# Per-sequence weights gathered by indirect DMAs from GpSimd instead of plain DMAs at register-held categories

**Profile.** The page is one execution under the profiler, slowest core; times in us unless marked ns, Lnnn a source line. Parts: engine busy times, 40 slices in busy tenths (PEclk is TensorE's granted clock), DMA queues, the critical chain, the costliest instruction groups (busy, mean ns, idle before and its releaser), DMA issues.

```text
span 250.7 us, 4594 instructions
## 1 busy us (share of the span) xinstructions
PE 237.7 (95%) x1350; PEld 181.9 (73%) x1350; DVE 177.7 (71%) x614; ACT 53.3 (21%) x137; POOL 28.3 (11%) x42
## 2 busy tenths in 40 slices
PE   3668999999999999999999999999999999999994
PEld 2345778777777887777788777777877777788783
DVE  0149987776688777667877766787777668876795
ACT  3253212122121221212212121121212212121100
POOL 1025111110011111001111110111111001111100
PEclk9999999999999999999999999999999999999999
DMA  3898543342344333333443333344343323000001
GB/s 101 278 312 282 169 127 105 107 117 93 91 124 126 114 100 118 97 103 104 126 127 106 106 88 112 99 126 128 107 103 114 98 71 99 24 22 5 19 23 39
DMA packets 28938, 27.61 MB, mean 110 GB/s; under 512 B 2250, under 2 KB 28914, under 8 KB 28914
## 3 DMA queue, kind: packets, MB, share of 16 engines
q1 hardware_dynamic: 28802, 27.27, 36.4%
q10 hardware_dynamic: 112, 0.05, 0.1%
HBM read 23.12 MB, written 4.19 MB: 109 GB/s over the span
## 4 chain that ended last, share of the span: by engine, by line
PE 92%; DVE 3%; DMA 2%; SPq 1%; issue 1%; ACT 1%; DVEq 0%
PE ps_exp L460 72%; PE ps_cond L431 13%; PE ps_back L441 3%; PE ps_turn L418 3%; DMA x_sb<-x_dram 1%; DVE we_lo L367 1%; DVE topf L316 1%; DVE acc L360 1%; DVE second L322 1%; DMA cats<-cat_dram 0%; SPq L139 0%; SPq L140 0%; ACT we_hi L251 0%; ACT h_tok L230 0%; ACT x_turn L224 0%
## 5 line engine op out<-in xcount | busy, mean ns | idle before, releaser
L460 PE MATMUL ps_exp<-we_hi,h_hi 128*128 128x512 f32 (+2 forms) x320 | 120.4, 376 | 2.8 <-DVE we_lo L367 2.1
L460 PE MATMUL ps_exp<-we_lo,h_hi 128*128 128x512 f32 (+2 forms) x320 | 111.9, 350 | 0.0
L460 PE MATMUL ps_exp<-we_hi,h_lo 128*128 128x512 f32 (+2 forms) x320 | 111.5, 348 | 0.0
L360 DVE SCALAR_TENSOR_TENSOR acc<-ps_exp,wt,acc 128x256 f32<-128x256 f32 x224 | 107.1, 478 | 5.0 <-PE ps_exp L460 0.2
L460 PEld LDWEIGHTS ps_exp<-we_hi,h_hi 128*128 128x128 f32 x320 | 60.5, 189 | 19.4 <-DVE acc L360 11.2
L460 PEld LDWEIGHTS ps_exp<-we_hi,h_lo 128*128 128x128 f32 x320 | 60.4, 189 | 8.4
L460 PEld LDWEIGHTS ps_exp<-we_lo,h_hi 128*128 128x128 f32 x320 | 60.6, 189 | 4.2
L299 DVE TENSOR_TENSOR h_f<-ps_back,bias_t 128x256 f32<-128x256 f32 x32 | 13.6, 425 | 55.5 <-PE ps_back L441 55.5
L197 POOL TENSOR_TENSOR h_lo<-h_f,h_hi 128x256 fp32r<-128x256 f32 x32 | 23.7, 742 | 203.5 <-ACT h_hi L238 203.5
L431 PE MATMUL ps_cond<-w_sb,x_turn 128*64 128x256 f32 x256 | 36.5, 408 | 0.0
L431 PEld LDWEIGHTS ps_cond<-w_sb,x_turn 128*64 128x64 f32 x256 | 16.1, 141 | 16.6 <-issue 12.3
(11 more groups left out here) (30 smaller groups left out, 63.2 us busy)
## 6 DMA issues: line engine op xcount, KB each, us to landing
w_sb<-W_dram SPq DMA_DIRECT2D x64, 256.0 KB, 2.9
x_sb<-x_dram SPq DMA_DIRECT2D x32, 128.0 KB, 2.3
out_dram<-acc SPq DMA_DIRECT2D x32, 128.0 KB, 1.7
we_f<-We_dram SPq DMA_DIRECT2D x8, 256.0 KB, 4.5
bias_sb<-bias_dram ACTq DMA_DIRECT2D x1, 32.0 KB
cats_all<-cat_dram ACTq DMA_DIRECT2D x1, 8.0 KB
cats<-cat_dram SPq DMA_DIRECT2D x1, 0.2 KB
gate_sb<-gate_dram ACTq DMA_DIRECT2D x1, 8.0 KB
```

What stands on the lines that cost most here:

```text
L360: nc.vector.scalar_tensor_tensor(out=acc[:, j, e % 2, :], in0=ps_exp[bank][:, at:at + D], scalar=wt[:, j, e:e + 1], in1=before, op0=ALU.mu ...
L460: last = nc.tensor.matmul(ps_exp[bank][:, 0:width], h[:, j, k, :], w[:, k, cols], start=(n == 1), stop=(n == 3 * K))
```

**Starting point.**

| | before |
|---|---|
| median of 3 runs | 253.45 us (252.69 to 253.55) |
| profiled execution: own time | 252.46 us |
| its span | 250.7 us |
| TensorE (PE) busy | 237.7 us, 95% |
| VectorE (DVE) busy | 177.7 us, 71% |
| ScalarE (ACT) busy | 53.3 us, 21% |
| GpSimd (POOL) busy | 28.3 us, 11% |
| share of PE in the chain that ended last | 92% |
| granted TensorE clock | 1.00 |
| DMA moved | 27.61 MB, mean 110 GB/s |

**Task.**

```python
# x (64, 64, 256) f32, cat (64,) int32 in 0..30, W (32, 256, 256), b (32, 256)
# gate_w (8, 256), We (8, 256, 256)
h = jnp.einsum('bti,bio->bto', x, W[cat]) + b[cat][:, None, :]
logits = jnp.einsum('btd,ed->bte', h, gate_w)
top_val, top_idx = jax.lax.top_k(logits, 2)
top_w = jax.nn.softmax(top_val, axis=-1)
y_all = jnp.einsum('btd,edm->btem', h, We)
out = x + jnp.sum(jnp.take_along_axis(y_all, top_idx[..., None], axis=2) * top_w[..., None], axis=2)
```

**Modification.** The categories are broadcast to all 128 partitions instead of 32. VectorE works out row numbers, category x 256 + k x 128 + partition, as floats and turns them into integers; `row_ok` tells that they are there. GpSimd loads W by indirect DMAs, each of which fetches 128 rows of 256 floats, one per partition, at the row numbers in one column of `row`: four for each tile (two sequences, two halves k) in place of two plain DMAs of SyncE. GpSimd issues the first sixteen ahead of its first h_low, and then four behind each h_low. SyncE no longer reads categories into registers or issues W loads, and its We loads wait for `row_ok`. The low parts of We groups 2 and 4 move from GpSimd to VectorE, behind the first choice of experts. Matmuls are as they were.

```diff
--- before.py
+++ after.py
@@ -46,10 +46,11 @@
 
         ident = sb("ident", [P, P])
         iota_e = sb("iota_e", [P, E])
-        iota_c = sb("iota_c", [C, 1])
-        cats = sb("cats", [1, B], I32)
-        cats_all = sb("cats_all", [C, B], I32)
-        cats_f = sb("cats_f", [C, B])
+        iota_p = sb("iota_p", [P, 1])
+        cats_all = sb("cats_all", [P, B], I32)
+        cats_f = sb("cats_f", [P, B])
+        row_f = sb("row_f", [P, K, B])
+        row = sb("row", [P, K, B], I32)
         onehot_c = sb("onehot_c", [C, B])
         bias_sb = sb("bias_sb", [C, D])
         bias_t = sb("bias_t", [P, K, B])
@@ -84,7 +85,8 @@
         ps_back = pb("ps_back", [P, K, P])
         ps_exp = [pb(f"ps_exp{j}", [P, 512]) for j in range(BANKS)]
 
-        cats_in = sem("cats_in")
+        rowf_ok = sem("rowf_ok")
+        row_ok = sem("row_ok")
         small_in = sem("small_in")
         x_in = [sem(f"x_in{j}") for j in range(XRING)]
         w_in = [[sem(f"w_in{j}_{b}") for b in range(BT)] for j in range(RING)]
@@ -127,48 +129,32 @@
             return (u // XRING + 1) * 16
 
         def in_w(u):
-            return (u // RING + 1) * 16
+            return (u // RING + 1) * 16 * K
 
         @block.sync
         def _(sp):
             def load_x(u):
                 sp.dma_start(x_sb[:, u % XRING, :], x_t[u]).then_inc(x_in[u % XRING], 16)
 
-            def load_w(u):
-                for b in range(BT):
-                    c = sp.value_load(cats[0:1, u * BT + b:u * BT + b + 1], min_val=0, max_val=C - 1)
-                    sp.dma_start(w_sb[:, u % RING, b], W[bass.ds(c, 1)].rearrange("a (k p) o -> p (a k) o", p=P)
-                                 ).then_inc(w_in[u % RING][b], 16)
-
             def load_we(n):
                 for e in EXPERTS[n]:
                     sp.dma_start(we_f[:, :, e * D:(e + 1) * D], We[e].rearrange("(k p) m -> p k m", p=P)
                                  ).then_inc(we_in[n], 16)
 
-            sp.dma_start(cats[:], cat.rearrange("(a b) -> a b", a=1)).then_inc(cats_in, 16)
             load_x(0)
-            sp.wait_ge(cats_in, 16)
-            load_w(0)
             load_x(1)
-            load_w(1)
+            load_x(2)
+
+            sp.wait_ge(row_ok, 1)
             load_we(0)
-            load_x(2)
             load_we(1)
-            load_w(2)
+            load_x(3)
             load_we(2)
-            load_x(3)
             load_we(3)
             load_we(4)
-            load_w(3)
             for u in range(4, XRING):
                 load_x(u)
-            for u in range(2):
-                sp.wait_ge(conded, u + 1)
-                load_w(u + RING)
             for u in range(TILES):
-                if u + 2 + RING < TILES:
-                    sp.wait_ge(conded, u + 3)
-                    load_w(u + 2 + RING)
                 sp.wait_ge(added, (u + 1) * E)
                 sp.dma_start(out_t[u], acc[:, u % RING, 1, :]).then_inc(stored[u % RING], 16)
                 if u + XRING < TILES:
@@ -182,11 +168,21 @@
             nc.gpsimd.memset(ident[:], 0.0).then_inc(filled, 1)
             nc.gpsimd.iota(iota_e[:], pattern=[[1, E]], base=0, channel_multiplier=0,
                            allow_small_or_imprecise_dtypes=True).then_inc(filled, 1)
-            nc.gpsimd.iota(iota_c[:], pattern=[[0, 1]], base=0, channel_multiplier=1,
+            nc.gpsimd.iota(iota_p[:], pattern=[[0, 1]], base=0, channel_multiplier=1,
                            allow_small_or_imprecise_dtypes=True).then_inc(filled, 1)
             pool.wait_ge(filled, 3)
             nc.gpsimd.affine_select(out=ident[:], in_=ident[:], compare_op=ALU.not_equal, fill=1.0, base=0,
                                     pattern=[[-1, P]], channel_multiplier=1).then_inc(ident_ok, 1)
+
+            def load_w(u):
+
+                for b in range(BT):
+                    for k in range(K):
+                        col = u * BT + b
+                        pool.indirect_dma_start(
+                            w_sb[:, u % RING, b, k], None, W.rearrange("c i o -> (c i) o"),
+                            bass.IndirectOffsetOnAxis(ap=row[:, k, col:col + 1], axis=0)
+                            ).then_inc(w_in[u % RING][b], 16)
 
             def h_low(u):
                 j = u % RING
@@ -204,16 +200,18 @@
                                         we_hi[:, :, E + cols.start:E + cols.stop].bitcast(F32),
                                         ALU.subtract).then_inc(welo_ok[n], 1)
 
-            h_low(0)
-            we_low(2)
-            h_low(1)
-            we_low(4)
-            for u in range(2, TILES):
+            pool.wait_ge(row_ok, 1)
+            for u in range(RING):
+                load_w(u)
+            for u in range(TILES):
                 h_low(u)
+                if u + RING < TILES:
+                    pool.wait_ge(conded, u + 1)
+                    load_w(u + RING)
 
         @block.scalar
         def _(act):
-            act.dma_start(cats_all[:], cat.partition_broadcast(C)).then_inc(small_in, 16)
+            act.dma_start(cats_all[:], cat.partition_broadcast(P)).then_inc(small_in, 16)
             act.dma_start(bias_sb[:], bias).then_inc(small_in, 16)
             act.dma_start(gate_sb[:], gate).then_inc(small_in, 16)
 
@@ -287,7 +285,13 @@
             nc.vector.tensor_copy(cats_f[:], cats_all[:]).then_inc(catsf_ok, 1)
             dve.wait_ge(catsf_ok, 1)
             dve.wait_ge(filled, 3)
-            nc.vector.tensor_scalar(onehot_c[:], cats_f[:], iota_c[:, 0:1], None, ALU.is_equal).then_inc(onehot_ok, 1)
+            nc.vector.tensor_scalar(row_f[:, 0], cats_f[:], float(D), iota_p[:, 0:1], ALU.mult, ALU.add).then_inc(rowf_ok, 1)
+            dve.wait_ge(rowf_ok, 1)
+            for k in range(1, K):
+                nc.vector.tensor_scalar_add(row_f[:, k], row_f[:, 0], float(k * P)).then_inc(rowf_ok, 1)
+            dve.wait_ge(rowf_ok, K)
+            nc.vector.tensor_copy(row[:], row_f[:]).then_inc(row_ok, 1)
+            nc.vector.tensor_scalar(onehot_c[:], cats_f[0:C, :], iota_p[0:C, 0:1], None, ALU.is_equal).then_inc(onehot_ok, 1)
 
             def cond_sum(u):
                 j = u % RING
@@ -379,7 +383,9 @@
             top_experts(0)
             top_as_float(0)
             one_hots(0)
+            we_low(2)
             we_low(3)
+            we_low(4)
             denominator(0)
             hot_sum(0)
             inverse(0)
```

**Estimate beforehand.** TensorE was taken to set the steady pace, unchanged, so the loss lies in the start: +8.7 - 3 + 1 + 1.5, about +8 us, giving 261.5 us, range 257 to 271.

**After the run.** New time over old: 1.0405, so slower.

| | before | after |
|---|---|---|
| median | 253.07 us (252.35 to 253.55, 4 runs) | 263.29 us (262.86 to 263.5, 4 runs) |
| ratio, 95% interval | | 1.0405, 1.0374 to 1.0437 |
| profiled execution: own time, span | 252.46 us, 250.7 us | 263.41 us, 261.6 us |

What follows compares the result with a forecast made beforehand.

Steps and rivals of the forecast that it cites:

- sum of 8.2 us: At the start: +8.7 for the late first expert matmul, - 3 of returned waits, + 1 for VectorE, + 1.5 for TensorE.
- The steady part keeps its pace: Steady part: TensorE stays the pace-setter at about 7.1 us per tile if one indirect load takes under 1.6 us.
- The price of one indirect load: GpSimd's issuing at the start: 1.1 us assumed per load, putting the last of sixteen issues near 22.5 us.
- two bounds: Limits around the load's assumed price: SyncE's 0.8 us per load and 1.6 us from GpSimd's free steady time.
- When the first load can be issued: At the start: row numbers exist about 1 us after the small loads land at 3.78 us; GpSimd then issues.
- What comes back: After the first expert matmul, 8.7 us late: 3 us of waits returned, less costs on VectorE and TensorE.
- old waits for we_lo: Early expert matmuls, 14.61 to 23.35 us: some 5.5 us of work stretched by waits, so about 3 us come back.
- we_lo on VectorE: At the start: VectorE has all of we_lo 2 to 4 behind the first gate result, costing about 1 us.
- slow TensorE: First expert matmuls: TensorE, idle before, starts slower, costing another 1 to 2 us.
- The strongest counter-case: At the start: 0.4 us per indirect load keeps h_lo(0) at 12 us, giving 253.5 us; chance 0.04 within 0.5%.
- The other worry: Issuing may hold up VectorE's casts and small operations; beyond its slack, about a quarter of the time, every tile slows.

**Why the prediction was right, and where its terms were off.**

**The outcome and its cause.** The forecast was 261.5 us, some 8 us slower, all of it at the start. The kernel took 263.29 us against 253.07 us, 10.2 us slower. The main cause is that GpSimd issues sixteen indirect loads in front of its first subtraction, h_lo(0) (the low part of h for tile 0), without which no expert matmul can start. Each holds it for 0.95 us and the next begins 0.30 us later, so they last from 6.01 to 25.87 us. The proof is a pair of runs with W loaded by plain DMAs. With indirect loads of 64-byte rows, which nobody used, left in GpSimd's list the kernel took 262.63 us; without them it took 252.68 us. And with only W of the first four tiles loaded by plain DMAs, the other 112 indirect loads untouched, it took 252.40 us against 252.62 us for the kernel before, measured beside it. The forecast's sum of 8.2 us came out near the measured time in part because two errors ran against each other: it had the first expert matmul 4.4 us too early, and it gave back 1.3 us too little after it.

**The steady part keeps its pace: right.** The prediction asked that four loads fit into about 6.4 us of free GpSimd time per tile. They take 4 x 1.25 = 5.0 us. From 100 to 150 us GpSimd was busy for 31.17 us instead of 4.93, and TensorE was busy for all 50.

**The price of one indirect load: too low.** It was put at 1.1 us, between two bounds. It was 1.25 us, so sixteen took 19.9 us and not 17.6: 2.3 us of the 4.4. The Trainium skill, "Perfetto Trace Analysis", section "DMA Instruction — SWDGE (GPSIMD)", says that the profiled end of such an instruction is the moment its last descriptor has been generated, not that of the data. The traces fit that: the bar was 0.95 us long for 128 rows of 1,024 bytes and of 64 bytes alike, while W's rows took 2.8 us from issue to landing in the median, and up to 6.9 us in the crowded start.

**When the first load can be issued: too early.** The prediction took the time at which the small loads landed before, 3.78 us, and added 1 us. They landed at 4.72 us, the row numbers took 1.0 us on VectorE, and the first load began at 6.01 us: 1.2 us more. What moved the landing was not tried by itself. The broadcast categories are now 32 KB instead of 8; with these and SyncE's old order of loads VectorE's first cast began at 4.23, 4.23 and 4.49 us in three runs, with the new order at 4.49, 4.74 and 4.80 us, so part of the delay was there without the new order.

**h_lo(0) itself: 0.83 us before, 1.78 us after.** A term the prediction lacked, 1.0 us. VectorE's we_lo(1), the low part of the second group of We, had begun 0.5 us before it and ran beside it, 1.74 us long instead of 1.23. In two runs in which no such subtraction ran beside h_lo(0), it took 0.73 and 0.74 us; in a third, where we_lo(1) began 0.3 us after it, h_lo(0) took 0.74 us and we_lo(1) 1.51. The Trainium skill, "SBUF — State Buffer", section "Who interferes with whom", says that a VectorE instruction with two inputs in SBUF contends with a GpSimd instruction that reads SBUF. Both are of that kind here, and the trace agrees that they hold each other up (1.78 us against 0.74, 1.74 against 1.23).

**What comes back: the net was too small.** The first expert matmul was forecast 8.7 us late and was 13.1 us late. After it the prediction gave back 3 us of old waits for we_lo, the low parts of We, took 1 us for we_lo on VectorE and 1.5 us for a slow TensorE: 0.5 us net. The net was 1.8 us: at the third of tile 0's three groups of six wide (512-column) expert matmuls the lag had fallen to 11.3 us. The windows from the first expert matmul to that point, first before and then after, split it up (columns: us, busy us of TensorE, its weight loads, VectorE, ScalarE and GpSimd, clock, DMA share, GB/s):

```profile
14.60:23.35 8.75, 5.92 (x31) 4.04 (x29) 7.28 (x11) 5.18 (x9) 4.32 (x3) 1.00 1.00 322
27.72:34.62 6.90, 6.90 (x29) 5.15 (x29) 4.96 (x13) 2.15 (x4) 5.71 (x6) 1.00 0.25 76
```

TensorE was idle for 2.8 us of this stretch before and never is now: the 3 us of old waits were right. The same matmuls take 1.0 us longer, where 1.5 us was forecast. The 1 us for we_lo never came: from 27.72 us on TensorE waited for nothing, and with the two low parts of We moved to VectorE, the row numbers worked out and W still loaded by plain DMAs the kernel took 252.68 us. That TensorE was slow shows in the distance from one wide matmul to the next: 0.43 us until 31.34 us, which for 512 columns is 1.2 columns per ns and so the 1.2 GHz level, and 0.23 us from 32.29 us on, 2.2 columns per ns, which only the 2.4 GHz level allows. It had idled for 3.77 us right before. The granted clock in the rows reads 1.00 for this stretch, too, so only the spacing shows it.

**Why it could not have been the same.** The strongest counter-case, 0.4 us per load, had h_lo(0) stay at 12 us and the time at 253.5 us. The load cost three times that. The counter-case also left out that W now comes late: h_hi(0), the high part of h that h_lo(0) needs, was there only at 20.98 us. What cheaper loads alone would have given was not tried. The other worry, VectorE's small operations held up by GpSimd, came to little: from 100 to 150 us the mean of `first`, a comparison of 128 x 8 numbers, was 290 ns against 231, and VectorE's total 36.90 us against 36.44.

**What the prediction left out: a second delay behind the first.** SyncE no longer interleaves W with We and x but issues all of We as soon as the row numbers exist. These loads took 76% of the DMA engines' time from 9.5 to 17.5 us and W's 25%, and TensorE's first multiplication by W (cond) waited until 16.93 us, where it began at 8.29 us before. In the changed kernel this cost little or nothing: holding most of We and x back until W of tile 0 was there let the first cond begin at 12.89 us, and h_lo(0) still started at 25.94 us (262.51 us in all, not clearly less). But it limits the cure: with twelve loads instead of sixteen ahead of h_lo(0) the kernel took 260.28 us, 3.0 us less and not the 5 us that GpSimd was free earlier, because the chain that ended last now led through a load of W that landed 6.54 us after its issue.

**What to carry to other kernels.**

An indirect load issued from GpSimd costs that engine time by the instruction, here 1.25 us per 128 rows, of 1,024 or of 64 bytes, so count the issues that stand in its list ahead of the first result somebody waits for. A prefetch that is free in the steady part can be the whole critical path at the start: fill the ring from an engine with nothing else to do, as the run at 252.40 us did, or put the first compute ahead of the later fills, of which twelve loads instead of sixteen gave back 3.0 us. And when loads move to another queue, look at what now goes ahead of them on the shared DMA engines; the order that one queue gave is lost.

**What the hardware showed that was not expected.**

- An indirect load of 128 rows mostly held GpSimd for 0.94 to 0.95 us with rows of 1,024 and of 64 bytes (1.10 us for the first in the list); 0.30 us lay between two in a row, 0.16 us between a subtraction and a load.
- Beside VectorE's subtractions it is now the load that is stretched and now VectorE. Beside three we_lo subtractions of VectorE (2.95 us together from 27.31 us, in the run with twelve loads ahead) one indirect load took 1.97 us, and the next 1.42 us:

```profile
27.31 2.95 DVE L372 TENSOR_TENSOR we_lo<-we_f,we_hi 128x1024 fp32r<-128x1024 f32 x3
27.38 1.97 POOL L182 DMA_INDIRECT w_sb<-W_dram,row  x1 [0.16 <-issue]
29.66 1.42 POOL L182 DMA_INDIRECT w_sb<-W_dram,row  x1 [0.31 <-issue]
```

In the changed kernel a load that began 0.1 us before the same three subtractions, and the next one beside them, took 0.95 us each, and VectorE needed 3.53 us for the three:

```profile
30.34 0.95 POOL L182 DMA_INDIRECT w_sb<-W_dram,row  x1 [0.30 <-issue]
30.45 3.53 DVE L371 TENSOR_TENSOR we_lo<-we_f,we_hi 128x1024 fp32r<-128x1024 f32 x3
31.59 0.95 POOL L182 DMA_INDIRECT w_sb<-W_dram,row  x1 [0.30 <-issue]
```

In both stretches the side that began first kept its time; no run varied that alone.
